# A Mamba block and a mixture of experts on one core: five tiles of sixteen for GpSimd, and other orders at both ends

## The diff under test

- POOL_TILES has five of each 16 tiles instead of four.
- The first window's delta is written straight into the buffer that the decays read, instead of to memory and back; its decays and its products with x wait for VectorE's write.
- Slots are counted in 256 parts instead of 16, all of AT and BANK_USE is new, and the queue's issues are numbered in one sequence, in which the first expert weights, b1 and the zeros have places of their own. In the first window all of SiLU comes ahead of softplus.
- Turning y has two parts: the product D * x, and the transposes that wait for y.
- "slots" is split: "owners" (which expert has a block, and the shares) is a piece of its own, and the shares have two buffers. The combine of batch 6 is laid behind the router of batch 7.
- From use 1153 on, side work takes turns in eight PSUM banks: two, the three of decay and the three of h_t.
- carried_h lies in the convolution's buffer.

```diff
-POOL_TILES = (2, 6, 10, 14)
+POOL_TILES = (1, 4, 7, 10, 13)
...
-PARTS = 16
+PARTS = 256
...
+FIRST_EW = (-35811, -35810)
+B1_AT = -35809
+ZERO_AT = -35808
...
+TAIL_USE = 1153
...
-    if piece in ("dbc_mm", "router_mm", "r1_mm", "conv_mm"):
+    if piece in ("dbc_mm", "router_mm", "r1_mm", "conv_mm", "y_turn"):
...
-        "delta_store": ("sp", lambda b: [(w, c) for w in (2 * b, 2 * b + 1) for c in range(EC)]),
-        "delta_load": ("sp", lambda b: [(w, c) for w in (2 * b, 2 * b + 1) for c in range(EC)]),
+        "delta_store": ("sp", lambda b: [(w, c) for w in (2 * b, 2 * b + 1) if w for c in range(EC)]),
+        "delta_load": ("sp", lambda b: [(w, c) for w in (2 * b, 2 * b + 1) if w for c in range(EC)]),
...
+    after_scans, after_tiles = set(), set()
+    n_tail = N_SIDE + N_DECAY + N_H_T
     for use, (product, _) in filled.items():
-        bank_of[product] = use % N_SIDE
-        if use >= N_SIDE:
-            bank_before[product] = filled[use - N_SIDE][1]
+        at = use - TAIL_USE
+        if at < N_SIDE:
+            bank_of[product] = use % N_SIDE
+            if use >= N_SIDE:
+                bank_before[product] = filled[use - N_SIDE][1]
+            continue
+        bank_of[product] = at % n_tail if at % n_tail >= N_SIDE else (TAIL_USE + at % n_tail) % N_SIDE
...
-        carried_h = sb("carried_h", [P, N, EC])
+        carried_h = conv_diag[:, 0, 0:N * EC].rearrange("p (n c) -> p n c", n=N)
...
         side = [ctx.enter_context(nc.psum_tensor(f"side{i}", [P, BANK], F32)) for i in range(N_SIDE)]
+        side += [decay[:, i, :] for i in range(N_DECAY)] + h_t
...
+            if its_first and (piece, product) in after_scans:
+                engine.wait_ge(scanned, NU)
...
                 elif piece == "y_turn":
-                    b, s, c = index
+                    b, s, c, part = index
...
-                    if c:
+                    if w and c:
                         dve.wait_ge(done["u_mul"], nth("u_mul", w, c - 1))
                         dve.wait_ge(done["delta_store"], 16 * nth("delta_store", w, c - 1))
...
-                    op = dve.e.scalar_tensor_tensor(out=prep_half[:, half_of], in0=side[bank_of["dt_mm", index]][:, :],
+                    into = prep_half if w else delta[:, c, :]
+                    op = dve.e.scalar_tensor_tensor(out=into[:, half_of], in0=side[bank_of["dt_mm", index]][:, :],
...
-                        dve.wait_ge(done["r2_mm"], nth("r2_mm", b - 1, BLOCKS - 1))
-                        dve.wait_ge(done["comb_mm"], nth("comb_mm", b - 1, TB - 1))
...
+                elif piece == "owners":
+                    b, = index
+                    dve.wait_ge(done["slots"], nth("slots", b))
+                    if b:
+                        dve.wait_ge(done["r2_mm"], nth("r2_mm", b - 1, BLOCKS - 1))
...
-                act.wait_ge(delta_in[c], 16 * (w + 1))
+                if w:
+                    act.wait_ge(delta_in[c], 16 * w)
+                else:
+                    act.wait_ge(done["delta"], nth("delta", 0, c, its.start // BANK))
...
-                    op = pool.e.tensor_tensor(xu[:, d, c, :], xu[:, d, c, :], prep_half, ALU.mult)
+                    its_delta = prep_half if w else delta[:, c, :]
+                    op = pool.e.tensor_tensor(xu[:, d, c, :], xu[:, d, c, :], its_delta, ALU.mult)
...
+                    if b:
+                        sp.wait_ge(done["comb_mm"], nth("comb_mm", b - 1, TB - 1))
```

More of the change, by code:

```diff
@@ new lines @@
+    "tok_load": [-35840, -35839, -35778, -35775, -35690, -35686, -35539, -35532, -35384, -35378, -35232, -35222,
+        -35073, -35068, -34921, -34911],
+    "const_load": [-35838, -35837, -35836, -35835, -35834, -35833, -35832, -35831, -35830, -35829, -35828],
+    "dt_bias_load": [-35827, -35826],
+    "tok_stats": [-256, -255, -253, -252, 24064, 24065, 27904, 28160, 87040, 87296, 91138, 91392, 151296,
+        152576, 156672, 157440, 217344, 217600, 222464, 222465, 282880, 283136, 287489, 288514, 348672, 348673,
+        352768, 352769, 413952, 414208, 419584, 419585, 523264, 523265, 526084, 526085, 526089, 526090, 526094,
+        526095],
@@ new lines @@
+    "tok_var": [-254, -251, 24320, 28416, 87552, 93184, 154368, 158208, 218368, 225792, 284161, 289280, 348928,
+        353024, 414464, 420610, 523520, 526087, 526091, 526096],
+    "neg_a": [-35839],
+    "tok_rstd": [-35840, -35839, 24064, 28160, 87552, 98816, 154624, 158208, 219136, 227328, 284160, 290305,
+        349184, 353280, 414720, 421376, 525824, 525826, 525827, 525828],
+    "tok_apply": [-35840, -35838, -35837, -35836, 25600, 25601, 28928, 28929, 89089, 89344, 99584, 99586,
+        154880, 154881, 159488, 160000, 219392, 219393, 227840, 228096, 285184, 285440, 292864, 293632, 349952,
+        351232, 354048, 354304, 417024, 417280, 421888, 422144, 525569, 525570, 525571, 525572, 525581, 525582,
+        525586, 525587],
@@ new lines @@
+    "xn_turn": [1536, 1537, 1538, 1543, 26112, 26113, 29440, 29696, 89856, 89857, 99841, 101120, 155136, 156160,
+        159745, 160256, 219905, 220160, 228353, 228864, 285696, 286720, 293376, 293888, 351744, 351747, 355072,
+        355073, 417282, 419328, 422400, 422401],
+    "cw_make": [-35837, -35836, -35834, -1024, 2560, 4608, 6144, 7168],
+    "xn_copy": [-35835, -35834, -35833, -35824, 26368, 26369, 29696, 29697, 90368, 90369, 100096, 100864,
+        155904, 156672, 160768, 160769, 219905, 220160, 228609, 228610, 285441, 286976, 293634, 293888, 351744,
+        352256, 355072, 355073, 417792, 419328, 422400, 422401],
@@ new lines @@
+    "d_make": [-35838],
+    "cw_store": [-35824, -35816, -35812, -35807, -35803, -35800, -35798, -35795],
+    "proj": [1539, 1540, 1541, 1542, 1544, 1545, 1546, 1547, 30208, 30209, 32768, 33024, 34816, 35072, 36352,
[4 rows of a table added]
+    "d_store": [-35825],
+    "xz_copy": [-35832, -35830, -35828, -35826, -35822, -35820, -35818, -35816, 30464, 30720, 33280, 33536,
[5 rows of a table added]
+    "tap": [-250, -249, -248, -247, -246, -245, -244, -243],
+    "d_load": [-35818, -35560, -35401, -35245, -35093, -34935, -34782, -34737],
+    "xn_store": [-35823, -35772, -35660, -35527, -35367, -35213, -35064, -34908],
@@ new lines @@
+    "xz_store": [-35822, -35821, -35820, -35819, -35770, -35764, -35761, -35757, -35657, -35653, -35649, -35644,
+        -35525, -35518, -35515, -35509, -35366, -35362, -35359, -35353, -35211, -35207, -35204, -35199, -35063,
+        -35052, -35049, -35041, -34906, -34897, -34894, -34888],
+    "silu_x": [-35823, -35814, 11008, 38912, 72960, 110080, 138753, 171009, 204289, 238848, 272129, 304640,
+        337920, 369666, 403457, 435712, 468482],
+    "dbc_mm": [1548, 1549, 1550, 1551, 11520, 11776, 12544, 12545, 39424, 40192, 40448, 41472, 76544, 76800,
[4 rows of a table added]
@@ new lines @@
+    "dbc_copy": [-35813, -35812, 12288, 13312, 40448, 41472, 76544, 78080, 112384, 113152, 140800, 141824,
+        173824, 180224, 205824, 207360, 241408, 247552, 273409, 273924, 307456, 313344, 338688, 340480, 371968,
+        378880, 404992, 405504, 438016, 444672, 469505, 470016],
+    "c_turn": [1552, 1553, 19201, 19712, 41984, 41986, 79362, 83456, 118016, 118017, 142848, 142849, 177665,
+        185856, 208128, 208387, 245249, 249344, 273925, 275968, 310786, 314881, 339459, 341248, 375296, 383234,
+        406016, 406017, 441856, 452098, 472576, 472577],
@@ new lines @@
+    "c_copy": [-35811, -35810, 19456, 19457, 41728, 41985, 79872, 83456, 117504, 117760, 142592, 142849, 177920,
+        185600, 207872, 208641, 245249, 249344, 274177, 275969, 311296, 314881, 339713, 342016, 375040, 382979,
+        405760, 405761, 441857, 452353, 472322, 472323],
+    "dt_mm": [1554, 1555, 1556, 1557, 1558, 1559, 1560, 1561, 12288, 19200, 19968, 19969, 21248, 21249, 22016,
[9 rows of a table added]
+    "softplus": [-35809, -35808, -512, -256, 0, 1, 2, 3, 12544, 18944, 19968, 19969, 21248, 21249, 22528, 22529,
[9 rows of a table added]
@@ new lines @@
+    "delta": [-242, -241, -240, -239, -238, -237, 256, 512, 18688, 19200, 20224, 20480, 21504, 21760, 22528,
[9 rows of a table added]
+    "x_store": [-35817, -35791, -35754, -35705, -35638, -35557, -35503, -35405, -35347, -35249, -35191, -35094,
+        -35037, -34939, -34882, -34785],
+    "b_store": [-35815, -35787, -35752, -35701, -35632, -35555, -35481, -35403, -35325, -35247, -35170, -35088,
+        -35017, -34937, -34860, -34784],
+    "b_row_load": [-35814, -35813, -35805, -35804, -35801, -35797, -35794, -35792, -35788, -35786, -35785,
[21 rows of a table added]
@@ new lines @@
+    "u_mul": [-35835, -35833, -512, -511, 19456, 20480, 21504, 22528, 43520, 44544, 45824, 47104, 79360, 80896,
[4 rows of a table added]
+    "delta_store": [-35783, -35782, -35780, -35779, -35750, -35748, -35747, -35744, -35698, -35696, -35695,
[4 rows of a table added]
+    "ew_load": [-35684, -35682, -35680, -35676, -35675, -35671, -35669, -35665, -35664, -35663, -35662, -35658,
[29 rows of a table added]
```

(127 more changed lines are left out.)

224 lines of the change are left out of this document (43 added, 181 removed), and 663 rows, old and new, of tables (AT, BANK_USE).

## The program it belongs to

```python
# Mamba branch (once forward, once on the reversed sequence), ED = 512, N = 16
x = silu(causal_depthwise_conv(xz_half))
dbc = x @ Wx.T                                   # 64 for delta, 16 for B, 16 for C
delta = softplus(dbc[..., :64] @ Wdt.T + b_dt)
dA = exp(delta[..., None] * A)
bx = delta[..., None] * B[:, :, None, :] * x[..., None]
h = dA_t * h + bx_t                              # scan over time
y = sum_n h * C + Dp * x;  y = y * silu(z)
out = (y_forward + y_backward) * 0.5 @ W_out.T
# experts
probs = softmax(flat @ router_w + router_b);  top_k(probs, 2)
mixed = sum over the two of prob * (gelu(flat @ rw1[e] + rb1[e]) @ rw2[e] + rb2[e])
moe = gelu(flat @ sw1 + sb1) @ sw2 + sb2 + mixed
# whole
x = x + layernorm(mamba(layernorm(x)));  x = x + layernorm(moe(layernorm(x)))
```

## The kernel as it stood

| | before |
|---|---|
| median of 3 runs | 4417.94 us (4411.51 to 4418.87) |
| the profiled execution | 4422.2 us span, mean granted TensorE clock 0.895 |
| PE (TensorE) busy | 3604.0 us, 81% |
| DVE (VectorE) busy | 3788.5 us, 86% |
| ACT (ScalarE) busy | 3101.8 us, 70% |
| POOL (GpSimd) busy | 3504.8 us, 79% |
| DMA | 159 GB/s, 705 MB |
| chain that ended last | DVE 29%, PE 25%, POOL 16%, issue 15%, ACT 11%, DMA 3% |

### Its profile

How to read it: one execution, slowest core, us unless ns; L and a number is a source line. 1 busy time by engine, 2 the same in 40 slices (tenths; PEclk the granted TensorE clock), 3 DMA queues, 4 the chain that set the end, 5 groups by cost and what they waited for, 6 DMA issues and landing times.

```text
span 4422.2 us, 57941 instructions
## 1 busy us (share of the span) xinstructions
PE 3604.0 (81%) x18192; PEld 2562.9 (58%) x18192; DVE 3788.5 (86%) x4688; ACT 3101.8 (70%) x5179; POOL 3504.8 (79%) x2085
## 2 busy tenths in 40 slices
PE   4767596888879887798878887798987989788877
PEld 1444454666546655567555774556655665567656
DVE  3999999898998989899898988989999898989710
ACT  4667576787767876688766887678876787668543
POOL 3898887888878888788887888878887888878611
PEclk7878697999979999899879998899998999889988
DMA  6233142556435663357433674345743565336555
GB/s 196 91 107 104 69 150 75 191 183 214 155 104 172 205 210 130 105 182 245 153 124 131 197 238 147 125 151 194 230 141 107 179 220 188 130 113 204 167 167 182
DMA packets 375805, 705.06 MB, mean 159 GB/s; under 512 B 31937, under 2 KB 205514, under 8 KB 371530
## 3 DMA queue, kind: packets, MB, share of 16 engines
q1 hardware_dynamic: 363210, 667.79, 46.0%
q0 software_dynamic: 12288, 33.57, 2.3%
HBM read 529.82 MB, written 171.44 MB: 159 GB/s over the span
## 4 chain that ended last, share of the span: by engine, by line
DVE 29%; PE 25%; POOL 16%; issue 15%; ACT 11%; DMA 3%; SPq 1%; DVEq 0%; POOLq 0%; ACTq 0%
DVE h L1396 10%; POOL drive L1895 9%; DVE h L1393 7%; DVE y L1405 6%; PE h_t L1170 5%; PE side L1204 4%; PE side L1341 4%; PE side L1333 3%; ACT decay L1610 2%; POOL y L1913 2%; POOL xs_dram L1970 2%; DMA expert_w<-in_w 1%; PE side L1318 1%; DVE stats L1450 1%; POOL work L1982 1%
## 5 line engine op out<-in xcount | busy, mean ns | idle before, releaser
L1895 POOL TENSOR_TENSOR drive<-xu,b_row 128x1024 f32<-128x1024 f32 x960 | 2262.7, 2362 | 386.5 <-DVE h L1396 238.8
L1610 ACT ACTIVATE decay<-delta,neg_a 128x512 f32<-128x512 f32 x2048 | 1401.8, 692 | 747.0 <-DVE h L1396 424.5
L1170 PE MATMUL h_t<-ident,h 128*128 128x128 f32 x8192 | 1332.0, 301 | 523.4 <-DVE y L1405 253.4
L1170 PEld LDWEIGHTS h_t<-ident,h 128*128 128x128 f32 x8192 | 1060.1, 155 | 979.1 <-DVE y L1405 373.1
L1405 DVE SCALAR_TENSOR_TENSOR y<-h_t,c_col,y 128x512 f32<-128x512 f32 x1488 | 1085.9, 730 | 54.0 <-PE h_t L1170 52.9
L1913 POOL TENSOR_TENSOR y<-y,scaled 128x512 f32<-128x512 f32 x496 | 631.8, 1274 | 119.4 <-ACT scaled L1631 118.4
L1396 DVE TENSOR_TENSOR_SCAN h<-decay,h,drive 128x512 f32<-128x512 f32 x512 | 654.1, 1278 | 38.6 <-ACT decay L1610 18.6
L1396 DVE TENSOR_TENSOR_SCAN h<-decay,drive 128x512 f32<-128x512 f32 x512 | 622.0, 1215 | 71.9 <-ACT decay L1610 45.8
L1393 DVE TENSOR_TENSOR_SCAN h<-decay,h,drive 128x512 f32<-128x512 f32 x448 | 573.1, 1279 | 44.7 <-ACT decay L1610 23.1
L1393 DVE TENSOR_TENSOR_SCAN h<-decay,drive 128x512 f32<-128x512 f32 x448 | 544.5, 1215 | 76.4 <-POOL drive L1895 55.7
L1204 PE MATMUL side<-prep_work,conv_diag 128*128 128x512 f32 x960 | 460.9, 605 | 27.3 <-DMA prep_work<-xz_dram 19.3
(11 more groups left out here) (205 smaller groups left out, 4355.7 us busy)
## 6 DMA issues: line engine op xcount, KB each, us to landing
expert_w<-in_w SPq DMA_DIRECT2D x350, 512.0 KB, 4.5
b_row<-b_dram SPq DMA_DIRECT2D x240, 512.0 KB, 4.2
x_dram<-xu SPq DMA_DIRECT2D x16, 2048.0 KB, 7.6
delta_dram<-prep_work SPq DMA_DIRECT2D x64, 512.0 KB, 2.9
delta<-delta_dram SPq DMA_DIRECT2D x64, 512.0 KB, 4.9
ys_dram<-work SPq DMA_DIRECT2D x40, 512.0 KB, 6.5
work<-xs_dram SPq DMA_DIRECT2D x38, 512.0 KB, 4.4
h<-in_w SPq DMA_DIRECT2D x34, 512.0 KB, 5.5
```

The costliest lines, as they stand in the source:

```text
L1170: t = pe.e.transpose(h_t[i % N_H_T][:, c * P:(c + 1) * P], its_h[:, c, :], ident[:, :])
L1610: act.e.activation(decay[:, i % N_DECAY, :], delta[:, c, its], ACT.Exp, scale=neg_a[:, c, w % 2, n:n + 1]).then_inc(decay_made, 1)
L1895: op = pool.e.tensor_tensor(drive[:, k % N_DRIVE, :], xu[:, w % 2, c, :], b_row[:, row % N_B_ROW, :], ALU.mult)
```

## Measured

Change in run time: -1.0%.

The changed kernel takes 4372.2 us, the median of 4 runs (4368.3 to 4379.4), against 4418.4 us before: a ratio of 0.990, with a 95% interval of 0.9884 to 0.9916. That is 46 us less where 103 us were forecast: the time lies in the upper end of the range (4265 to 4375 us), but the gain is less than half of the one named.

A forecast was written before the change was run, and what follows sets the result against it. The prediction took VectorE to set the pace over most of the run, with GpSimd close behind. Its terms gave 4418 - 55 - 25 - 20 - 3 = 4315 us, range 4265 to 4375 us.

The forecast's parts named there:

- 55 us in the middle: Middle of the run: of 90 us VectorE sheds, 55 us shorten the run, since three drive buffers will not hide every delay.
- 25 us at the start: Start: delta kept on chip and later zero stores start scans some 10 us earlier without another pause; 25 us with SiLU/softplus orders.
- 20 us and 3 us at the end: End: combine of the last batch but one moved where TensorE waits for scatters, 20 us; further PSUM banks, 3 us.
- 124 tiles of 730 ns, 90 us: Summed tiles over the run: 620 instead of 496 go by GpSimd, so VectorE sheds 124 x 730 ns = 90 us.
- The strongest way to the other side: Whole run: GpSimd becomes slower, its 158 us count fully against 90 shed and 48 gained, about 4440 us; chance of slower 0.06.

## Review

### Why the prediction was wrong

The prediction had four terms: 55 us in the middle, 25 us at the start, 20 us and 3 us at the end, 103 us in all. The medians moved by 46 us (ratio 0.990, interval 0.9884 to 0.9916). The step that failed is the first term: that VectorE, busy over 90% of the middle, would pass on 55 of the 90 us that it sheds. The middle, the 14 of 16 windows between the two ends, got 19 us shorter. The changed kernel with four tiles of 16 put back splits this, by its profile: the fifth tile for GpSimd saves 28 us there, and the rest of the change costs 9 us.

**What VectorE sheds.** The forecast was 124 tiles of 730 ns, 90 us; it was 120 tiles, and VectorE was busy 96 us less over the whole (3788.5 and 3692.7 us). That the two numbers are close is in part luck. The changed kernel with four tiles of 16 instead of five is busy 3765.2 us, so the fifth tile frees 72.5 us, or 0.60 us for each tile, not 0.73 us: a tile overlaps with its neighbours on VectorE. The other 23 us lie between two kernels with the same number of tiles; some of them are instructions that were longer in the profile of before (first scans took 1215 ns against 1207 ns). In the middle VectorE was idle 301 us before, 339 us with the rest of the change alone, and 374 us with the fifth tile as well.

**Why it came back.** The main cause of the small gain is that most of what the fifth tile frees on VectorE comes back as waiting there: 35 of 63 us in the middle. With four tiles of 16 instead of five on the new placement of side work (the new AT and BANK_USE) the kernel took 0.9972 of the time before instead of 0.990, and the middle 3595.6 us instead of 3567.5 us. How much comes back depends on the placement. On the old one the same tile, number 7 added to 1, 4, 10, 13, freed 61 us, and all of it came back and 14 us more (middle 3620.9 us without it, 3635.2 us with it). The five tiles on the old placement made the kernel 60 us slower than the kernel before on the same chip (4471.7 and 4411.5 us), and four tiles moved from 2, 6, 10, 14 to 1, 4, 10, 13, with no instruction added to any engine, took 1.0098 of the time before. The old placement fits its own four tiles, with a middle of 3587 us. With four tiles at 1, 4, 10, 13 the middle takes 3596 us on the new placement against 3621 us on the old, and with five 3568 us against 3635 us. So the 19 us of the middle are the change of both together: of the new placement's worth there, 68 us at five tiles, 49 us only undo what the moved and added tiles would cost on the old one. The new placement with tiles 2, 6, 10, 14 was not run, so what it is worth without moved tiles is not known.

**What holds VectorE instead.** Its waits for tiles from TensorE went from 46 to 108 us and those for decays from 80 to 101 us. But with four tiles on the new placement they are 93 and 89 us: the fifth tile adds 14 us of waits for tiles, 12 us for decays and 7 us for drives, and no single one of them carries the loss. Leaving out half of TensorE's side products took 45 us off the middle and brought the waits for tiles down to 64 us, so that part of the waiting is tiles that stand behind side products in TensorE's order. It is not what eats the fifth tile, whose worth was 24 us with half of the side products left out and 28 us with all. The strongest way to the other side named in the prediction, a GpSimd that becomes the slower engine, did not happen on the new placement: waits for drives did not grow over the kernel before, the fifth tile made the kernel faster, and with most of the fifth tile's add left out (97 us of GpSimd's busy time in the middle) the kernel took 4372.0 us (ratio 0.9885), as it did with most of its scale left out on ScalarE (4371.7 us, 0.9885), against 0.990 with both in full. The waits then moved: with the add left out those for drives fell by 10 us and those for tiles rose by 11 us. What in the order turns 35 of the 63 us into waits is therefore still open. That the size of the loss depends on the placement is shown; a single hand-off behind it is not, and leaving out the added scale and the added add together was not tried.

The Trainium skill, page "PSUM — Partial Sum Buffer", section "Engine vs sequencer instructions", says that the queues of ScalarE, VectorE and GpSimd are strictly first in, first out. The trace after agrees for VectorE: when it stood 5.7 us for one tile behind 7.2 us of TensorE's side products, until 1566.32 us, the scan behind that tile started only at 1566.99 us, though the last decay was written by 1562.3 us and the drive by 1561.6 us. The Trainium skill, page "Perfetto Trace Analysis", section "Optimizing Scalar/DVE Operations", warns that moving work between VectorE and GpSimd might not help because they share an SBUF read port. If that sharing were the loss here, instructions that do the same work would be expected to take longer; they did not, with 730 and 728 ns for a tile, 1215 and 1207 ns for a scan and 1274 ns both times for GpSimd's add. The loss measured here is waits and not longer instructions.

**The start.** The forecast of 25 us measured 20.6 us to the first scan of the second window. Scans begin 9.7 us earlier, and the pause of 14.6 us before the second block's first scan, which ended with the load of delta, is gone; 3.9 us of waiting for a drive are there in its place. So the mechanism held and the term was 4 us too large. No run took this part alone; it stands by the two traces.

**The end.** The forecast of 23 us measured 17.9 us from the last scan to the end, but its mechanism was wrong in part. The combine of the last batch but one was to fall where TensorE waits for the scatters. Six of its eight tiles stand in the chain between the last router and the ranks (the products that give each token its slot), 16 us of it, so they still delay the first scatter. What was won is ahead of that: from the last scan to the transposes of y it was 25.6 us and is 7.7 us, since the combine no longer stands there; and from these to the router 48 us and now 40 us, while router to first scatter went from 19 to 29 us. Behind the first scatter 2.5 us were won. The 3 us forecast for the further banks cannot be set against this number: they are in use ahead of the first scatter too, where the last router and the combine write into banks of h_t. The parts of the end were not taken apart by runs.

### What to carry to other kernels

In a kernel whose engines each run a fixed interleaving of a main stream and side work, a shift of work between engines is not priced by busy time alone: here the same fifth tile, which frees 61 to 63 us of VectorE's time in the middle, came out between 28 us gained and 14 us lost, by the placement around it. Count the waits that the busiest engine already has, and ask which of them would simply be reached sooner. In this case less than half of what was freed came through even with the new placement, and nothing with the old one. Price an instruction by what its engine's busy time loses without it, not by its own length, where neighbours overlap (0.60 and not 0.73 us here). Test such a change by crossing the two, old and new order with old and new split: the two traces of before and after do not tell the fifth tile's 28 us gained from the 9 us that the rest costs.

### What the runs showed that was not expected

Moving three of the four tiles by one or two places (2, 6, 14 to 1, 4, 13, with 10 kept), with no instruction added to any engine, costs about 1.0% (ratio 1.0098, 1.0071 to 1.0125; 36 us between the medians on one chip).

The length of VectorE's instructions differs a little between profiles: a first scan of 512 steps took 1215 ns in the profile of before, 1206 to 1208 ns in eight others on both placements, and 1211 to 1213 ns in the kernel with tile 8 added. With 960 such scans that is up to 8 us, enough to matter when profiles, and not timed ratios, are compared.

With half of TensorE's side products left out its mean granted clock in the middle was lower, 0.87 against 0.91, at 2618 us of busy time instead of 2974 us.
